# Segment sums of a graph network moved from a stage of their own into the edge stage

**Profile.** The page is one execution under the profiler, slowest core; times in us unless marked ns, Lnnn a source line. Parts: engine busy times, 40 slices in busy tenths (PEclk is TensorE's granted clock), DMA queues, the critical chain, the costliest instruction groups (busy, mean ns, idle before and its releaser), DMA issues. The chain is left out here.

```text
span 4294.1 us, 53326 instructions
## 1 busy us (share of the span) xinstructions
PE 3380.7 (79%) x16000; PEld 2290.4 (53%) x16001; DVE 2066.2 (48%) x3906; ACT 1341.2 (31%) x1747; POOL 1201.3 (28%) x1102
## 2 busy tenths in 40 slices
PE   5598888888577766563079998899899998899754
PEld 2244444444355543242057876688567876788522
DVE  2155545545476645256535653466345643455422
ACT  0165566565433323121312321133112321132111
POOL 0276565665144441344110011100110011000222
PEclk9899998998798788687589999999999999999857
DMA  2355555554233220343300010000100010000125
GB/s 77 84 156 155 165 158 155 160 160 148 93 123 118 112 99 20 88 125 110 128 24 27 26 52 25 12 30 18 53 18 30 29 46 25 18 30 21 35 80 166
DMA packets 208685, 343.59 MB, mean 80 GB/s; under 512 B 72781, under 2 KB 86383, under 8 KB 208580
## 3 DMA queue, kind: packets, MB, share of 16 engines
q1 hardware_dynamic: 99732, 213.36, 14.1%
q0 software_dynamic: 90880, 106.08, 8.9%
q10 hardware_dynamic: 17968, 22.83, 2.0%
HBM read 251.94 MB, written 89.83 MB: 80 GB/s over the span
## 5 line engine op out<-in xcount | busy, mean ns | idle before, releaser
L475 PE MATMUL p_B<-w,hid 128*125 128x512 f32 x1280 | 595.3, 625 | 103.1 <-DVE hid L509 102.9
L475 PEld LDWEIGHTS p_B<-w,hid 128*125 128x125 f32 x1280 | 250.4, 199 | 426.5 <-issue 411.5
L1710 ACT ACTIVATE b_area<-b_area,b_neg 125x1250 f32<-125x1250 f32 x160 | 214.1, 1338 | 662.8 <-DVE b_neg L2004 662.8
L1865 PE MATMUL b_bank<-self_in,b_probT 125*125 125x128 f32 x3200 | 376.2, 273 | 2.4 <-DVE b_area L2037 2.4
L1865 PEld LDWEIGHTS b_bank<-self_in,b_probT 125*125 125x125 f32 x3200 | 364.9, 188 | 20.5 <-issue 20.5
L2001 DVE CUSTOM_DVE_ANT_0 b_area<-b_bank,b_area 125x1250 f32<-125x1250 f32 x160 | 233.6, 1460 | 243.0 <-PE b_bank L1834 207.4
L1834 PE MATMUL b_bank<-b_KT,b_q_parts 128*125 128x512 f32 (+1 forms) x1440 | 320.7, 368 | 32.0 <-DVE b_top L2001 27.6
L1648 POOL TENSOR_TENSOR b_q_parts<-agg,b_q_parts 128x500 fp32r<-128x500 f32 x40 | 46.4, 1159 | 905.0 <-ACT b_q_parts L1705 905.0
L1789 PE MATMUL b_bank<-b_zT,b_area 128*128 128x250 f32 x1280 | 281.2, 380 | 4.9 <-ACT b_zT L1669 4.9
L558 POOL TENSOR_TENSOR msg_parts<-msg_cur,msg_parts 125x512 fp32r<-125x512 f32 x147 | 197.1, 1346 | 309.1 <-ACT msg_parts L652 309.1
L1834 PEld LDWEIGHTS b_bank<-b_KT,b_q_parts 128*125 128x125 f32 x1440 | 236.1, 191 | 75.5 <-DVE b_top L2001 29.7
(11 more groups left out here) (309 smaller groups left out, 5734.8 us busy)
## 6 DMA issues: line engine op xcount, KB each, us to landing
msg_cur<-messages SPq DMA_DIRECT2D x196, 250.0 KB
messages<-agg SPq DMA_DIRECT2D x40, 1000.0 KB
b_area<-log_counts SPq DMA_DIRECT2D x40, 610.4 KB
f_w<-in_L_ffn_w ACTq DMA_DIRECT2D x24, 512.0 KB
f_rows<-expert_rows SPq DMA_DIRECT2D x27, 392.0 KB
expert_results<-f_result SPq DMA_DIRECT2D x27, 392.0 KB
attr<-in_attr_T ACTq DMA_DIRECT2D x78, 125.0 KB, 5.7
expert_rows<-no_rows SPq DMA_DIRECT2D x40, 206.0 KB
```

The source lines that it names most:

```text
L475: mm = pe.matmul(pB[:, j, :], hid[:, 1 - u, k, j * P:(j + 1) * P], w2[:, k, :], start=(k == 0), stop=(k == KC - 1))
L1710: act.activation(prob[:, h % 2, :], prob[:, h % 2, :], ACT.Exp, bias=neg[:, h % 2, :], accum_out=den[:, h % 2, :]).then_inc(s_P, 1)
L1865: mm = pe.matmul(att_sum[:, h * DH:(h + 1) * DH], probT[:, h % 2, t, :], V[:, t * D + h * DH:t * D + (h + 1) * DH], start=(t == 0), stop=( ...
```

**Timings so far.**

| | us or share |
|---|---|
| time, median of 3 runs | 4304.81 |
| the profiled execution: its time, its span | 4295.83, 4294.1 |
| busy: PE, VectorE, ScalarE, GpSimd | 3380.7 (79%), 2066.2 (48%), 1341.2 (31%), 1201.3 (28%) |
| PE busy, clock, DMA in 450 to 660 us (edge stage) | 179.37 of 210, 0.90, 157 GB/s |
| PE busy, clock, DMA in 1300 to 1480 us (segment sums) | 137.53 of 180, 0.83, 115 GB/s |
| products for the sums, all visits (L636) | x392: 8 for each visit of a group |
| ten pair products (L632), at full and at half clock | 0.74 and 1.27, one such row |

**Computes.**

```python
msg = mish(mish(concat([x[src], x[dst], edge_attr]) @ W1 + b1) @ W2 + b2)   # 20000 x 512
agg = segment_sum(msg, dst, 1250)                                          # 1250 x 512
out = mish(concat([x, agg]) @ W3 + b3) @ W4 + b4
y   = layer_norm(x + out) * gamma + beta
# for the attention: how often each pair (src, dst) occurs, 1250 x 1250
```

**Modification.** The edge stage makes the sums itself. The message is multiplied into `pre2` in place; for each node tile that a group reaches, VectorE makes a one-hot matrix for the 500 edges, TensorE multiplies it with the messages in fp32 into one PSUM bank, and VectorE adds the bank to `agg`, which is zeroed at the stage's start. The second layer's four PSUM banks become three. A table `keep.visits`, made in `node_products`, holds the first tile, the end tile and the visits so far of each group. The message store, its load, and the split into two parts are gone; the stage after makes the pair counts alone. `x` isn't kept through these stages but loaded again in `node_update`, whose start waits for it.

```diff
 def edge_messages(nc, core, a, keep):
...
-        pre2 = sb("pre2", [P, 2, GT, D])
-        msg = keep.agg[0:P, 0:2 * GT * D].rearrange("p (u j n) -> p u j n", u=2, j=GT)
+        pre2, th2 = sb("pre2", [P, 2, GT, D]), sb("th2", [P, GT, D])
+        hot = sb("hot_dst", [P, GT, P])
...
-        pB = core.ps("p2_B", [P, GT, 512], F32, ctx)
+        BANKS = GT - 1
+        pB = core.ps("p2_B", [P, BANKS, 512], F32, ctx)
+        sums = core.ps("p2_sums", [P, 512], F32, ctx)
...
+        def visits(eng, g, body):
+            word = eng.value_load(keep.visits[0:1, bass.ds(g, 1)], min_val=256 + 16, max_val=256 * (BEFORE + NG * NT))
+            tile = eng.snap(word & 15, min_val=0, max_val=NT - 1)
+            last = eng.snap((word >> 4) & 15, min_val=1, max_val=NT)
+            behind = eng.snap(word >> 8, min_val=1, max_val=BEFORE + NG * NT)
+            with eng.Fori(tile, last) as n:
+                n = n.with_bounds(min_val=0, max_val=NT - 1)
+                body(n, (n + behind).with_bounds(min_val=BEFORE, max_val=BEFORE + NG * NT))
...
         @block.sync
             def step(g, u, half):
                 if in_a(g):
+                    after(sp, s_A, KC * g)
                     fill(g)
-                if in_c(g):
-                    sp.wait_ge(s_msg, g - 1)
-                    sp.dma_start(keep.msg_dram[at(g - 2, GE), :].rearrange("(j p) n -> p j n", p=P),
-                                 msg[:, u, :, :]).then_inc(s_out[u], 16)
...
         @block.scalar
                 if in_c(g):
                     act.wait_ge(s_preB, GT * (g - 1))
-                    act.wait_ge(s_out[u], 16 * half + 16)
-                    act.activation(msg[:, u, :, :], pre2[:, u, :, :], ACT.Sigmoid, scale=-1.0).then_inc(s_sigB, 1)
+                    after(act, s_msg, g - 2)
+                    act.activation(th2[:, :, :], pre2[:, u, :, :], ACT.Sigmoid, scale=-1.0).then_inc(s_sigB, 1)
...
         @block.tensor
+            def gather_sums(n, v, u):
+                pe.wait_ge(s_hot, v + 1)
+                pe.wait_ge(s_added, v)
+                for j in range(GT):
+                    mm = pe.matmul(sums[:, :], hot[:, j, :], pre2[:, u, j, :], start=(j == 0), stop=(j == GT - 1))
+                mm.then_inc(s_sum, 1)
+            def second(g, u, j):
+                after(pe, s_preB, GT * (g - 2) + j + 1 if 0 < j < BANKS else GT * (g - 1) + (1 if j else 0))
+                for k in range(KC):
+                    mm = pe.matmul(pB[:, j % BANKS, :], hid[:, 1 - u, k, j * P:(j + 1) * P], w2[:, k, :],
+                                   start=(k == 0), stop=(k == KC - 1))
+                mm.then_inc(s_B, 1)
...
                 if in_b(g):
                     pe.wait_ge(s_hid, g)
-                    for j in range(GT):
-                        after(pe, s_preB, GT * (g - 2) + j + 1)
-                        for k in range(KC):
-                            mm = pe.matmul(pB[:, j, :], hid[:, 1 - u, k, j * P:(j + 1) * P], w2[:, k, :],
-                                           start=(k == 0), stop=(k == KC - 1))
-                        mm.then_inc(s_B, 1)
+                    second(g, u, 0)
+                if in_v(g, 3):
+                    pe.wait_ge(s_msg, g - 2)
+                    visits(pe, g - 3, lambda n, v: gather_sums(n, v, 1 - u))
+                if in_b(g):
+                    for j in range(1, GT):
+                        second(g, u, j)
...
         @block.vector
+            def mark_and_add(g, n, v):
+                ids = keep.node_id[:, at(n, P)].rearrange("p (a c) -> p a c", a=1).broadcast_to([P, GT, P])
+                dst = keep.dst_f[:, at(g, GT)].rearrange("p (j a) -> p j a", a=1).broadcast_to([P, GT, P])
+                dve.tensor_tensor(hot[:, :, :], ids, dst, ALU.is_equal).then_inc(s_hot, 1)
+                dve.wait_ge(s_sum, v + 1)
+                mine = keep.agg[0:P, at(n, D)]
+                dve.tensor_tensor(mine, mine, sums[:, :], ALU.add).then_inc(s_added, 1)
             def step(g, u, half):
...
+                if more(g):
+                    add_ends(g + 1, 1 - u, half + u)
+                if in_v(g, 3):
+                    visits(dve, g - 3, lambda n, v: mark_and_add(g - 3, n, v))
...
                 take_b(0)
                 take_b(1)
-                if more(g):
-                    add_ends(g + 1, 1 - u, half + u)
-                take_b(2)
                 if in_a(g):
                     dve.wait_ge(s_cosA, g + 1)
                     dve.tensor_tensor(hid[:, u, :, :], hid[:, u, :, :], th1[:, :, :], ALU.mult).then_inc(s_hid, 1)
-                take_b(3)
+                take_b(2)
                 if in_c(g):
                     dve.wait_ge(s_cosB, g - 1)
-                    dve.tensor_tensor(msg[:, u, :, :], pre2[:, u, :, :], msg[:, u, :, :], ALU.mult).then_inc(s_msg, 1)
+                    dve.tensor_tensor(pre2[:, u, :, :], pre2[:, u, :, :], th2[:, :, :], ALU.mult).then_inc(s_msg, 1)
+                take_b(3)
...
-def segment_sums(nc, core, a, keep):
+def pair_counts(nc, core, a, keep):
...
-            def body(n, u, g, v):
-                for j in range(GT):
-                    low_made(sp, v, j)
-                    sp.dma_start(msg[:, j, :], keep.msg_dram[at(GT * g + j, P), :]).then_inc(s_in[j], 16)
...
-                    dve.tensor_scalar(hot[:, j, :], keep.node_id[:, at(n, P)], dst, None, ALU.is_equal).then_inc(s_hot, 1)
                     dve.tensor_scalar(hot16[:, j, :], keep.node_id[:, at(n, P)], dst, None, ALU.is_equal).then_inc(s_hot, 1)
...
-                    low_made(pe, v + 1, j)
-                    for part in range(2):
-                        mm = pe.matmul(sums[:, u, :], hot[:, j, :], parts[:, part, j, :], start=False, stop=False, skip_group_check=True)
                     mm.then_inc(s_seg, 1)
...
 def node_update(nc, core, a, keep):
+            sp.dma_start(keep.x[:, :].rearrange("p (t d) -> p t d", d=D), a["x"].rearrange("(t p) d -> p t d", p=P)).then_inc(w_in, 16)
...
-            pe.wait_ge(w_in, 80)
+            pe.wait_ge(w_in, 96)
```

More of the change, by code:

```diff
@@ L40 @@
 LEAD = 2
+BEFORE = NT
 MASKED = -1.0e30
@@ L99, in node_products @@
         b3_rows = sb("b3_rows", [P, D])
+        x = sb("x_first", [P, NT * D])
         xn = sb("xn_cur", [P, 2, D])
@@ L112, in node_products @@
         cum = sb("cum_row", [1, NT])
-        ones_row = sb("ones_row", [1, NT])
+        tile_start, at_or_past = sb("tile_start", [NG, NT]), sb("at_or_past", [NG, NT])
+        reach = sb("reach", [NG, 2])
+        reach_row, visit_row, ones_row = sb("reach_row", [1, NG, 2]), sb("visit_row", [1, NG]), sb("ones_row", [1, NG])
         pT = ps("p1_T", [128, 2, 512])
@@ L123, in node_products @@
         s_extent, extent_out, extent_in = sem("p1_extent"), sem("p1_extent_out"), sem("p1_extent_in")
-        s_rng, s_bounds = sem("p1_rng"), sem("p1_bounds")
+        s_rng, s_bounds, s_reach = sem("p1_rng"), sem("p1_bounds"), sem("p1_reach")
         block = ctx.enter_context(nc.Block())
@@ L172, in _ @@
             act.dma_start(row[:, :].rearrange("a (n c) -> a n c", c=2), bounds[:, :]).then_inc(row_in, 16)
-            act.wait_ge(row_in, 16)
+            act.wait_ge(s_reach, 1)
+            act.dma_start(reach_row[:, :, :], reach[:, :]).then_inc(row_in, 16)
+            act.wait_ge(row_in, 32)
         @block.gpsimd
@@ L189, in _ @@
             pool.memset(ones_row[:, :], 1.0).then_inc(consts, 1)
-            pool.wait_ge(consts, 8)
+            pool.iota(tile_start[:, :], pattern=[[P, NT]], base=0, channel_multiplier=0,
+                      allow_small_or_imprecise_dtypes=True).then_inc(consts, 1)
+            pool.wait_ge(consts, 9)
             pool.affine_select(out=keep.ident[:, :], in_=keep.ident[:, :], compare_op=ALU.not_equal, fill=1.0, base=0,
@@ L200, in _ @@
         def _(pe):
-            pe.wait_ge(consts, 9)
+            pe.wait_ge(consts, 10)
             with pe.Fori(0, NT // 2) as i:
@@ L241, in normalise @@
                     dve.wait_ge(s_kept, LEAD + t - 1)
-                    dve.tensor_scalar(xn[:, u, :], keep.x[:, at(t, D)], mv[:, u, 0:1], rstd[:, u, :],
+                    dve.tensor_scalar(xn[:, u, :], x[:, at(t, D)], mv[:, u, 0:1], rstd[:, u, :],
                                       ALU.subtract, ALU.mult).then_inc(s_xn, 1)
@@ L257, in _ @@
             dve.wait_ge(dst_in, 48)
-            dve.wait_ge(consts, 9)
+            dve.wait_ge(consts, 10)
             dve.wait_ge(x_in, 16)
@@ L266, in _ @@
             dve.tensor_reduce(extent[:, 1:2], dst_rows[:, :], AX_X, ALU.min).then_inc(s_extent, 1)
+            dve.wait_ge(s_extent, 2)
+            step(dve.tensor_scalar(at_or_past[:, :], tile_start[:, :], extent[:, 1:2], None, ALU.is_le))
+            step(dve.tensor_reduce(reach[:, 0:1], at_or_past[:, :], AX_X, ALU.add))
+            step(dve.tensor_scalar(at_or_past[:, :], tile_start[:, :], extent[:, 0:1], None, ALU.is_le))
+            step(dve.tensor_reduce(reach[:, 1:2], at_or_past[:, :], AX_X, ALU.add))
```

(87 more changed lines are left out.)

11 lines of the change are left out of this document (5 added, 6 removed).

**Forecast.** TensorE was taken to bound the edge stage, GpSimd's split the segment sums. Edge stage +116, pair stage -248, `x` reload and visit table +17 gave -115 us: 4190 us predicted, range 4110 to 4270.

**Effect.** New time over old: 0.9556, so faster.

The changed kernel takes 4118.87 us, median of four runs (4106.56 to 4122.02), against 4308.06 us for the kernel before on the same chips: a ratio of 0.9556 with a 95% interval of 0.9533 to 0.958, or 189 us less.

A forecast was written before the change was run, and what follows sets the result against it.

The forecast's parts named there:

- TensorE bounds the edge stage and the store's wait will go: Edge stage: TensorE sets the pace; removing ScalarE's store wait saves 94 us, and the lower clock behind it an estimated 30.
- A visit costs TensorE 3.5 us of products: Edge stage: 49 visits of four fp32 products, 3.5 us each, all on TensorE's path, add 172 us.
- VectorE makes the one-hot later than TensorE is ready for it: Edge stage: late one-hots, with register loads and second visits, cost 1.7 us a step, 68 us in all.
- The stage of sums is paced by GpSimd's split: Old stage of segment sums: GpSimd splitting messages sets 8.8 us for each of 49 visits, 433 us.
- The pair stage then costs 2.6 to 4.0 us a visit and 185 us: Pair stage without loads, splits and sums: about 185 us with ten tile changes instead of 433, so -248 us.
- Reloading `x` adds 14 us: Ahead of the node update: loading the 2.5 MB of `x` again adds about 14 us.
- The visit table adds 3 us, and what the last store took the last visit takes: Visit table: adds 3 us; the last store's disappearance takes about as much as the last visit adds.
- The strongest slower way: Every visit: VectorE and TensorE wait for each other, pauses lower the clock; 227 us more, 4415 us; chance of slower 0.10.

**Why the prediction was right, and where it was not.**

The change made the kernel faster, 4118.9 against 4308.1 us, because the messages are no longer stored to HBM, loaded back and split in two. Two measurements show it. Without store and without the new visits (a visit is the products of one group of edges with one node tile's one-hot) the edge stage takes 767.5 us where the kernel before took 901.1: storing the messages had cost it 133.6 us, and putting the store back into that kernel, with the fills of expert rows on its queue as before, cost 155.6. And in the old stage of sums, 433.0 us, taking out both the load of the messages and their split into two parts left 327.4: these two had cost 105.6 us. Moving the products of the sums is itself a small loss: the visits cost the edge stage 187.2 us, and the old stage, freed of load and split, got 162.9 us shorter when it lost them (327.4 to 164.5). With the later wait for `x` (+25.3), the start (+2.5) and the gap between the stages (-7.2) this is the whole: -133.6 - 105.6 + 187.2 - 162.9 + 25.3 + 2.5 - 7.2 = -194.3 us to the node update in the profiled executions, -189 in the medians.

The time lay in the forecast range of 4110 to 4270 us, near its lower end; the sum had said -115 us. Most of the distance is one wait that was priced too high. Point by point:

- **TensorE bounds the edge stage and the store's wait will go (124 us).** Right: 133.6 us.
- **A visit costs TensorE 3.5 us of products (172 us).** Right: 3.54 us in the step that was read, 173 for all 49, of which 47, or 166 us, lie in the edge stage.
- **VectorE makes the one-hot later than TensorE is ready for it, 1.7 us a step with the register loads (68 us).** This term was mis-sized, and is the largest miss: all waits together cost the visits in the stage some 21 us (187.2 less 166), and the profile counts 23.0 us of TensorE idling before its products for the sums, 8.1 of them before the last two visits, behind the stage. I had added VectorE's operations up after the first layer's end; three of the four evictions run while TensorE still makes the first layer, and what is left takes just the 3.7 us in which TensorE does its first quarter of the second layer. The edge stage grew by 53.6 us instead of 116.
- **The stage of sums is paced by GpSimd's split.** This step failed. With the split removed alone the stage took 418.7 instead of 433.0 us and the kernel 4301.2: the load of the messages, a chunk of 250 KB every 2.04 us, was the pace, and the split stood close behind it, since without the load the stage still took 385.5. I had read the last wait before TensorE's product, which named GpSimd; GpSimd waited for ScalarE, and ScalarE for the DMA. The term came out near (-268.5 for -248) by luck: the change removes both.
- **The pair stage then costs 2.6 to 4.0 us a visit and 185 us.** Nearly: 2.9 us and 164.5, since VectorE's 0.65 us a chunk (125 edges) nearly sets the pace and the granted clock was 0.88, not half.
- **Reloading `x` adds 14 us.** Mis-sized: 25.3. Its 2.5 MB go ahead of the weights at 133 GB/s, where before that wait ran at 185.
- **The visit table adds 3 us, and what the last store took the last visit takes.** Nearly: the start grew by 2.5 us, and the gap to the next stage fell by 7.2 although the last two visits run in it.
- **The strongest slower way, VectorE and TensorE waiting for each other in every visit and a lower clock after it (227 us more; 4190 and 227 are 4417, not the 4415 given).** It did not happen: the edge stage ran at a granted clock of 0.99, before 0.92. Part of it does happen when the store is put back beside the visits: there VectorE waited 80.8 us for gathered rows, TensorE 84.5 us for the one-hot, the clock was 0.95, and the stage 98.8 us longer. The margin of the visits is thin.

The on-chip sums were not the only way to the gain. The kernel before, with its store, its load and its stage of sums all kept, took 4194.1 us when the split was dropped and each load of 125 rows was issued as 112 and 13. That is 114 of the 189 us. What a store cut in the same way, or moved off the queue of the fills, would give back of the rest, no run shows.

**What to carry to other kernels.**

Follow a wait back past the first engine it names: here the last in a chain of three was not the pace, and the beat of the first (2.04 us a chunk) told it. When two bounds stand within a tenth of each other, as here (418.7 and 385.5 us), removing one shows little, and only both together show what the stage can do. Before work is moved to avoid a slow transfer, look at the DMA engines' share while it runs and issue it cut in another way: here the share of 0.32 became 0.53, and the stage 98.7 us shorter.

**What the runs showed of the hardware.**

- Loads of 125 rows of 2 KB came at 250 KB in 2.04 us. A second queue brought no more: 113 GB/s in the stage with two, 120 with one, with the DMA engines' mean share at 0.30 and 0.32. In 112 and 13 rows the same bytes no longer held TensorE up, at a share of 0.53. From 1200 to 1400 us five or six packets of the load were under way at once in 94% of the time with 125 rows on one queue, and up to 18 in all but 0.3% of the time with 112 and 13 rows. How many engines each transfer used, no view here tells.
- VectorE's one-hot of 125 columns took 0.28 us alone, and 1.28 and 1.32 us in two cases where GpSimd's subtraction of 125x512 ran beside it; two of its lines in the stage of sums before, the first beside GpSimd's operation of 1205.40 to 1206.81 us, the second after one had ended:

```profile
1205.62 1.28 DVE L610 TENSOR_SCALAR hot_dst<-node_id,dst_f 125x125 fp32r x1
...
1212.09 0.28 DVE L610 TENSOR_SCALAR hot_dst<-node_id,dst_f 125x125 fp32r x1
```

  What holds the longer ones up, no run here shows.
- In the edge stage, the more TensorE idled the lower was its granted clock, but for the last two: 0.90 at 124.3 us idle of 923.1 (store put back, without visits), 0.92 at 108.5 of 901.1 (before), 0.95 at 90.6 of 1053.5 (store and visits), 0.98 at 8.3 of 767.5 (neither) and 0.99 at 23.5 of 954.7 (after the change).
